# Weight units requested by ScalarE, and the routing behind the keys' low part

### Which function is being tuned?

```python
x = x + cross_attention(layernorm(x), ctx, wq, wk, wv, wo, rel_bias)   # 16 heads, softmax(q k + bias) v
# pooled attention, per batch along its 32 tokens
h = layer_norm(layernorm(x), gamma, beta)
keys, values = h @ Wk.T + bk, h @ Wv.T + bv
kw = exp((keys @ Wka.T + bka) / sqrt(256)); kw = kw / cumsum(kw)
x = x + cumsum(kw * keys) * values
# experts: 8 of them, 2 chosen for each token
logits = layernorm(x) @ gate_w
top_vals, top_idx = top_k(logits, 2)
mult = softmax over the experts within the jitter margin of each choice   # exp of (logit - top), masked
x = x + sum over the two: mult * ((silu(x @ w1[e]) * (x @ w3[e])) @ w2[e])
```

### Which lines change?

The loads of the raw weight units move from SyncE's stream into ScalarE's. Before, SyncE requested unit w + 2 behind the store of unit w, one step after that unit's cast; now ScalarE requests unit w + 1 right behind its cast of unit w, after waiting until GpSimd has done unit w - 1, which used the same buffer. The first two units are requested by ScalarE in step 4 instead of by SyncE ahead of the loop. SyncE's stores of units now come ahead of the step's transfers of statistics. On VectorE the choosing of the experts (`choose`) moves within its step, behind `low_k` and `invert_sums`. ScalarE's exponentials for the gates (`route_exp`) move from late in that step to early in the next one.

```diff
--- before.py
+++ after.py
@@ -340,18 +340,6 @@
             sp.dma_start(vecs[:], d["vecs"]).then_inc(s_pool, 16)
             sp.dma_start(m["x"][:, 2 * GT:TILES, :], x[:, 2 * GT:TILES, :]).then_inc(s_x[2], 16)
 
-            def unit_of(w):
-                t, k = w // 12, w % 12
-                name, q = ("w1", "w3", "w2")[k // 4], k % 4
-                if name == "w2":
-                    return d[name][t].rearrange("(c p) n -> p c n", p=P)[:, 2 * q:2 * q + 2, :]
-                return d[name][t].rearrange("(c p) n -> p c n", p=P)[:, q // 2, FH * (q % 2):FH * (q % 2 + 1)]
-
-            def load_unit(w):
-                src = unit_of(w)
-                to = unit_raw[:, w % 2].rearrange("p (c n) -> p c n", c=2) if w % 12 >= 8 else unit_raw[:, w % 2]
-                sp.dma_start(to, src).then_inc(s_uraw[w % 2], 16)
-
             def store_unit(w):
                 sp.wait_ge(s_ulo, w + 1)
                 at = 512 * (w % 12)
@@ -385,23 +373,19 @@
                         sp.dma_start(spread_of(c)[to:to + DH].rearrange("p k c x -> p (k c) x"),
                                      src[r:r + 1].broadcast_to([DH, KINDS * CH, tokens(c)])).then_inc(s_stin, 16)
 
-            load_unit(0)
-            load_unit(1)
             sp.wait_ge(s_pad, 1)
             sp.dma_start(d["xs"][ZERO_ROW:ZERO_ROW + P, :], padrow[:]).then_inc(s_padded, 16)
             for n in range(STEPS):
                 if n + RING + 2 < B:
                     load_ctx(n + RING + 2)
+                for w in units_at(n - 1):
+                    store_unit(w)
                 for c in due(n, K_STAT):
                     store_stats(c)
                 for c in due(n, K_SPREAD):
                     spread_stats(c)
                 for c in due(n, K_BACK + 1):
                     store_x2(c)
-                for w in units_at(n - 1):
-                    store_unit(w)
-                    if w + 2 < UNITS:
-                        load_unit(w + 2)
             sp.wait_ge(s_padded, 16)
 
         def gpsimd(pool):
@@ -907,6 +891,18 @@
                 act.wait_ge(s_dmin, c + 1)
                 act.activation(ew[:, 0:SIZES[c]], dmin[:, 0:SIZES[c]], ACT.Exp).then_inc(s_ew, 1)
 
+            def unit_of(w):
+                t, k = w // 12, w % 12
+                name, q = ("w1", "w3", "w2")[k // 4], k % 4
+                if name == "w2":
+                    return d[name][t].rearrange("(c p) n -> p c n", p=P)[:, 2 * q:2 * q + 2, :]
+                return d[name][t].rearrange("(c p) n -> p c n", p=P)[:, q // 2, FH * (q % 2):FH * (q % 2 + 1)]
+
+            def load_unit(w):
+                src = unit_of(w)
+                to = unit_raw[:, w % 2].rearrange("p (c n) -> p c n", c=2) if w % 12 >= 8 else unit_raw[:, w % 2]
+                act.dma_start(to, src).then_inc(s_uraw[w % 2], 16)
+
             def high_unit(w):
                 act.wait_ge(s_uraw[w % 2], 16 * (w // 2 + 1))
                 after(act, s_ust[w % 2], 2 * 16 * (w // 2))
@@ -930,6 +926,8 @@
             for n in range(STEPS):
                 if n + 2 < B:
                     high_ctx(n + 2)
+                for c in due(n, K_GATES):
+                    route_exp(c)
                 for c in due(n, K_Z):
                     norm_z(c, 0)
                 for c in due(n, K_X3):
@@ -941,6 +939,9 @@
                     exps(n)
                 if n + 1 < B:
                     high_k(n + 1)
+                if n == U_FIRST - 4:
+                    load_unit(0)
+                    load_unit(1)
                 if n == 8:
                     act.wait_ge(s_pool, 80)
                     act.mul(bka16[:], vecs[:, 4, :], float(D) ** -0.5).then_inc(s_bka, 1)
@@ -968,10 +969,11 @@
                         key_exp(c, half, banks(c, n))
                     for c in due(n, K_VALS + half):
                         keep_values(c, half, banks(c, n))
-                for c in due(n, K_CHOOSE):
-                    route_exp(c)
                 for w in units_at(n):
                     high_unit(w)
+                    if w >= 1 and w + 1 < UNITS:
+                        act.wait_ge(s_ulo, w)
+                        load_unit(w + 1)
                 if n + 1 < B:
                     keep_v(n + 1)
                 if n < B:
@@ -1248,8 +1250,6 @@
                 for half in range(CH):
                     for c in due(n, K_KW + half):
                         pool_keys(c, half)
-                for c in due(n, K_CHOOSE):
-                    choose(c)
                 for c in due(n, K_GATES):
                     gates(c)
                 for c in due(n, K_PLACE):
@@ -1258,6 +1258,8 @@
                     low_k(n + 1)
                 if n < B:
                     invert_sums(n)
+                for c in due(n, K_CHOOSE):
+                    choose(c)
                 for c in due(n, K_INV + 1):
                     invert_weights(c, 2, 3, False)
                 for c in due(n, K_BACK):
```

### Where does the old version spend its time?

One profiled execution on the slowest core, in us unless ns is written; L12 is line 12 of the kernel. 1 busy time (PEld: TensorE's weight loads), 2 busy tenths in 40 slices (PEclk: granted clock), 3 DMA queues, 4 the chain that ended last, 5 costly groups with the idle time before them and its releaser, 6 DMA issues.

```text
span 1783.5 us, 44777 instructions
## 1 busy us (share of the span) xinstructions
PE 1663.8 (93%) x12785; PEld 1464.9 (82%) x12786; DVE 1053.1 (59%) x3093; ACT 898.2 (50%) x2199; POOL 959.5 (54%) x1570
## 2 busy tenths in 40 slices
PE   5999999989989989999989777999999999999997
PEld 4988888879778778788887656888888888888886
DVE  4676686876867867957857775443333443343443
ACT  3776766667667667667667421222222222222222
POOL 4578777787786886886877642222222222222222
PEclk8999999999999999999999878999999999999999
DMA  4435445354264264364363255142334252333110
GB/s 136 133 113 169 128 112 170 97 174 142 89 182 143 91 179 125 109 180 128 105 180 109 85 190 200 42 142 82 108 110 147 77 184 79 139 111 109 40 40 11
DMA packets 129251, 217.95 MB, mean 122 GB/s; under 512 B 19352, under 2 KB 82382, under 8 KB 125008
## 3 DMA queue, kind: packets, MB, share of 16 engines
q1 hardware_dynamic: 114032, 139.77, 26.5%
q0 software_dynamic: 14496, 75.81, 12.1%
q10 hardware_dynamic: 576, 0.54, 0.1%
HBM read 664.24 MB, written 74.28 MB: 414 GB/s over the span
## 4 chain that ended last, share of the span: by engine, by line
PE 43%; POOL 20%; issue 9%; DMA 7%; DVE 3%; SPq 3%; ACT 1%; POOLq 0%; DVEq 0%; ACTq 0%
PE p L97 19%; PE py L97 10%; POOL ctxT_lo L412 4%; PE phT L1431 3%; POOL xs_scratch L487 3%; POOL unit_lo L480 3%; POOL qbd_hi L422 3%; POOL qbd_f L422 3%; DMA unit_raw<-in_w 2%; PE pk L97 2%; POOL qbd_lo L429 2%; DMA out_x<-ysb,owner 2%; DMA ysb<-out_x,owner 2%; PE pv L97 2%; PE ppt L586 1%
## 5 line engine op out<-in xcount | busy, mean ns | idle before, releaser
L97 PE MATMUL p<-wbuf,xT_hi 128*128 x1136 | 367.3, 404 | 1.0 <-DVE xT_lo L1599 1.0
L825 ACT ACTIVATE pr<-scores_biased,nmax 128x257 f32<-128x257 f32 x512 | 254.8, 500 | 98.1 <-DVE nmax L1007 85.5
L412 POOL TENSOR_TENSOR ctxT_lo<-ctxT_all,ctxT_hi 128x512 fp32r<-128x512 f32 x128 | 165.6, 1294 | 158.2 <-ACT ctxT_hi L810 158.2
L97 PEld LDWEIGHTS p<-wbuf,xT_hi 128*128 128x128 f32 x1136 | 204.6, 190 | 38.8 <-issue 1.4
L1392 POOL DMA_INDIRECT ysb<-out_x,owner x71 | 72.8, 1026 | 296.6 <-issue 184.7
L97 PE MATMUL p<-wbuf,xT_lo 128*128 x568 | 223.4, 393 | 0.0
L97 PE MATMUL py<-wbuf,hT_hi 128*128 x1136 | 210.2, 283 | 6.2 <-DVE hT_lo L1603 6.1
L1616 DVE TENSOR_TENSOR h<-g,p 128x512 f32<-128x512 f32 x142 | 97.6, 687 | 198.4 <-PE p L97 198.2
L1007 DVE CUSTOM_DVE_ANT_0 scores_biased<-psc,negbias_all 128x257 f32<-128x257 f32 x512 | 188.0, 422 | 34.0 <-DMA negbias_all<-rb_scratch 14.1
L97 PEld LDWEIGHTS py<-wbuf,hT_hi 128*128 128x128 f32 x1136 | 185.4, 191 | 19.5 <-issue 9.0
L1397 POOL DMA_INDIRECT out_x<-ysb,owner x71 | 72.7, 1024 | 217.3 <-DVE ysb L1609 216.4
(11 more groups left out here) (246 smaller groups left out, 4192.9 us busy)
## 6 DMA issues: line engine op xcount, KB each, us to landing
wbuf<-split_weights POOLq DMA_DIRECT2D x71, 6144.0 KB
wbuf<-split_weights POOLq DMA_DIRECT2D x79, 1536.0 KB
ctxT_all<-in_ctxT SPq DMA_DIRECT2D x128, 256.0 KB, 2.9
unit_raw<-in_w SPq DMA_DIRECT2D x96, 256.0 KB, 3.4
split_weights<-unit_hi SPq DMA_DIRECT2D x96, 256.0 KB, 2.5
split_weights<-unit_lo SPq DMA_DIRECT2D x96, 256.0 KB, 2.8
xt<-xs_scratch SPq DMA_DIRECT2D x71, 132.5 KB, 2.4
stat_spread<-stat_scratch SPq DMA_DIRECT2D x56, 128.0 KB, 4.7
```

The source lines that it names most:

```text
L97: mm = pe.matmul(out, stationary[a], moving[b], start=(first and i == 0), stop=(last and i == len(EXACT) - 1))
L412: pool.tensor_tensor(ctxT[1][:, n % 2], raw[:, n % RING], ctxT[0][:, n % 2].bitcast(F32), ALU.subtract).then_inc(s_cl, 1)
L825: act.activation(pr[:, n % 2, g, :], sc[:, g, :], ACT.Exp, bias=nmax[:, n % 2, g:g + 1], scale=-1.0, accum_out=rsum[:, n % 2, g:g + 1]).th ...
```

### How fast was the old version?

| | |
|---|---|
| time before, median of 3 runs (range) | 1788.38 us (1784.44 to 1788.95) |
| the profiled execution: time, span of the profile | 1785.19 us, 1783.5 us |
| TensorE busy | 1663.8 us (93%) |
| VectorE busy | 1053.1 us (59%) |
| ScalarE busy | 898.2 us (50%) |
| GpSimd busy | 959.5 us (54%) |
| unit loads: count, size, median from issue to landing | 96, 256 KB, 3.4 us |

### What was expected?

The prediction took TensorE to bound the attention loop, waiting only where another engine is late. It summed 1788.4 - 20 + 2 to about 1770 us, 8 times in 10 between 1757 and 1786.

### Did it help?

Slower: a run takes 0.85% more time than it did.

The changed kernel takes 1803.31 us (median of 5 runs, 1800.09 to 1806.23) against 1788.38 us for the kernel before in the same session: a ratio of 1.0085, 95% interval 1.0061 to 1.0109. It is slower by 0.85%: little, but clear of the noise.

A forecast was written before the change was run, and what follows sets the result against it.

The forecast's parts named there:

- the load leaves early enough: Attention loop: unit load leaves ScalarE's own queue behind the previous cast, a whole step early; ScalarE had lost 36.0 us.
- three quarters of TensorE's 26.7 us of waiting for the probabilities: Weighing matmuls' nine waits for ScalarE's copy of the turned probabilities: about 20 us of 26.7 expected to go.
- The price of the 96 requests: ScalarE's stream, before the values' copy: 0.4 to 0.8 us each, some 45 us, counted as 2 since ScalarE mostly idles.
- the strongest way to the other side: Requests delay ScalarE's copies at step's end; weighing pays 0.45 us in most of 96 steps, 43 us, about 1811; slower 0.10.
- The routing behind the keys' low part: Six loop steps: about 3.45 us of routing moves; scores start unwaiting, weighing waits instead; 0 us, give or take 3.

### Why was the prediction wrong?

The main cause: in the changed kernel a wait for GpSimd stands in ScalarE's stream, ahead of the copies that TensorE needs, and the copies stand behind it (5.19 us in one such step). Before the request for unit w + 1 it waits until GpSimd has made the low part of unit w - 1. In the one step of each group in which GpSimd is held up by the statistics, that wait came to 36.3 us in seven times, the same size as the 36.0 us of waiting for raw units that the change removed. With that wait taken away by a third buffer for raw units (the low part then written over the raw unit, to make room), the kernel took 1775.8 us, ratio 0.9932 to the kernel before; with it 1803.3 us, ratio 1.0085.

- The forecast that the load leaves early enough was right: ScalarE's eleven waits for raw units, 36.0 us, are gone. The step that failed is the one after it, that three quarters of TensorE's 26.7 us of waiting for the probabilities, about 20 us, would go with them. That waiting fell by 6.2 us only, to 20.5, because the new wait holds up the same copies: each of the seven waits of TensorE that are left ends 1.1 us after one of ScalarE's seven. With the third buffer no such wait was left. The sum priced the requests at 2 us and put the wait ahead of them at nothing, though the diff shows it in plain sight.
- The forecast left out a second part: the unit's two stores, which wait for GpSimd, now come ahead of the statistics' transfers in SyncE's queue. In the kernel before, that order alone cost 0.48% (0.30 to 0.66%). In the changed kernel GpSimd idled 36.2 us for the spread where it had idled 10.5, and TensorE's scores waited 17.7 us for GpSimd's masked queries where they had waited 0.7; with the statistics' transfers put back ahead of the stores, it was 25.3 and 0.7 us. The forecast missed by 33 us. By TensorE's waits in the two profiles, 13.8 of them are the gain that did not come (20 less 6.2), and 17.0 are this new wait.
- The two are not independent. With the stores first, as in the change, taking away the wait for GpSimd lowered the ratio from 1.0085 to 0.9932; with the statistics first again, it lowered nothing (1.0034 with the wait, 1.0035 without): then the stores are the late link, and ScalarE waits 43.3 and 41.6 us for a free buffer. So the gain, 11 us in the best of these runs against 18 that were forecast, comes only with the new place of the stores, which the forecast did not consider. What the runs share is that ScalarE stands, ahead of its copies, at whichever link of the unit's chain comes behind the statistics.
- The price of the 96 requests, forecast as 2 us, was none that can be seen: seven steps away from the statistics, one of each group of 16 and each with a request, took 53.28 us together before and 53.29 after. So the strongest way to the other side (0.45 us in most of the 96 steps, about 1811 us) came near the time by luck: it had every step pay, and no ordinary step got longer.
- The routing behind the keys' low part, forecast as 0 give or take 3 us, cost 2.3 us in the two steps of each group where it stands, all of it in one group, whose two steps took 17.04 us instead of 14.49. With the choosing put back ahead of the keys' low part they took 14.52. VectorE's timeline there in the changed kernel:

```profile
955.50 0.69 DVE L987 TENSOR_TENSOR kT<-pk,kT 128x512 fp32r<-128x512 f32 x1 [0.95 <-ACT kT L799]
...
956.19 0.34 DVE L1122 MAX8 top<-lg 128x8 f32<-128x8 f32 x4
...
958.68 1.19 DVE L1138 SCALAR_TENSOR_TENSOR marg<-fac,diff 128x64 f32<-128x64 f32 x1
959.91 0.69 DVE L1023 COPY prT<-ppt 128x512 f32<-128x512 f32 x1
```

and TensorE's of the same stretch:

```profile
960.70 1.79 PE L570 MATMUL ppt<-prT,v_all 128*64 128x128 f32 x16 [2.67 <-issue]
```

The keys' low part now comes at once, but the copy of the turned probabilities waits for 3.7 us of routing, and the weighing starts 2.67 us late (the view names no releaser for it; the copy ends 0.1 us before it). Of the 3.7 us, about 1 is one slow instruction, L1138, told in the last section. Before the change the scores of that step were late by 1.70 us. The wait was moved from one operand to another, as the forecast said, and not removed; the size lies within the 3 us that were allowed.

What stays open: how much of the 15 us each of the two parts (the wait and the order) holds, since each undone alone or both together gives another sum. No run undid the third, small part by itself, the later place of ScalarE's exponentials for the gates.

### What carries over to other kernels?

When a request moves into a compute engine's stream, price the waits that move with it before the request itself: whatever stands behind them in that engine now waits for the slowest engine in the chain of that buffer. Look at the step where that engine is latest, not at the usual one; here seven steps of 128 decided the sign. Another buffer for the raw data, so that the request needs no wait of its own, turned this change from 0.85% slower to 0.68% faster, but not with the unit's stores back behind the statistics (0.35% slower).

### What did the runs show of the hardware?

A request in ScalarE's stream ran beside ScalarE's own work. In the changed kernel's timeline the request that stands behind a cast in the program starts ahead of it:

```profile
522.09 0.41 ACTq L904 DMA_DIRECT2D unit_raw<-in_w  x1
...
522.23 0.62 ACT L909 CAST unit_hi<-unit_raw 128x512 fp32r<-128x512 f32 x1
```

A queue of its own didn't keep the loads out of the others' way. With the statistics' transfers put back ahead of the stores, as in the kernel before, and the loads on ScalarE's queue, the spread of the statistics took a median of 6.0 us from issue to landing (4.7 before) and the stores of the low parts 3.8 us (2.8 before). The Trainium skill says in DMA: Bandwidth & Descriptors, section "Issuing engines are not separate DMA queues", that transfers started by different engines run on the same 16 DMA engines and interleave; the trace agrees, by those landings, though no run moved the loads alone.

One small VectorE instruction, the margin of 128x64 elements (L1138) in the step with the late weighing, took 1.19 us where the median of the nine is 0.22 us, while GpSimd's subtraction for the context ran from 958.53 to 959.79 us. It is no accident of one trace: in all four kernels with the choosing behind the keys' low part, the margin of that step starts 0.14 to 0.15 us after this subtraction and takes 1.19 or 1.20 us. The other 59 margins in the seven traces, none of them beside a GpSimd subtraction, take 0.19 to 0.23 us. The Trainium skill says in SBUF — State Buffer, section "Who interferes with whom", that a VectorE instruction with two inputs in SBUF contends with a GpSimd instruction that reads SBUF; these four sightings agree (1.19 or 1.20 us, against at most 0.23 us elsewhere).
